# Expert tiles of a routed layer ordered by sequence, with the row scatter interleaved and a transposing load

### What does this kernel compute?

```python
def _L0_ffn_ref(x, router_w, router_b, w1, b1, w2, b2):
    logits = (x @ router_w.T + router_b) / TEMP
    topk_val, topk_idx = jax.lax.top_k(logits, K)          # K = 2 of 8 experts
    weights = jax.nn.softmax(topk_val, axis=-1)
    outs = jax.vmap(_expert_ffn, in_axes=(None, 0, 0, 0, 0))(xf, w1, b1, w2, b2)
    ...                                                    # silu(x wa) * (x wb), then w2: 128 -> 512 -> 128
    combined = (gathered * weights.reshape(-1, K, 1)).sum(axis=1)

x = x + 0.5 * _L0_ffn_ref(_layernorm(x), ...)
x = x + _L0_attn_ref(_layernorm(x), ...)                   # linear recurrence, complex diagonal
x = x + 0.5 * _L0_ffn_ref(_layernorm(x), ...)
```

### What was edited?

The table now lists whole tiles by the sequence that completes them, over all experts, and the partial tile of each expert last. Tile 0 waits for the scatters of sequence 0 alone, tile 1 for those of sequence 1, tile 9 for sequence 2, and tile 17 for sequence 3 and the padding. GpSimd issues the 16 scatters of sequence 3 two at a time behind the result scatters of tiles 0 to 7; the padding is written between the loads of tiles 4 to 12. A tile's fp16 halves come from DRAM by one transposing DMA straight into the layout that TensorE reads, four tiles deep, and its destination and weight columns by a second DMA; TensorE's transposes and VectorE's copy are gone. The preparation of the second bias (b2) stands earlier in the first layer.

```diff
@@ -31,8 +31,11 @@
 BUFS = 2
 STEP = 4
 PEEL = 6
-H0, H1 = 1, 1 + (NTILE - PEEL) // STEP
-REST = PEEL + (H1 - H0) * STEP
+ROW_PEEL, LOAD_PEEL = 10, 18
+SEGS = BATCH * NE
+WHOLE = [(TOPK * SEQ * (g + 1) - NE * (SLOT - 1) + SLOT - 1) // SLOT for g in range(BATCH - 1)]
+FIRST_OF = [0] + WHOLE
+NOWHERE = NE * NE * REG + NE - 1
 HALF = SEQ // 2
 CHUNK = 4
 NC = SEQ // CHUNK
@@ -259,9 +257,10 @@
             def peeled(t):
                 tile(t, t, lambda u: f * NTILE + t + u, lambda u, each: each * sent_before(f, t + u))
-            for t in range(PEEL):
+            steps = (NTILE - 1 - peel) // STEP
+            for t in range(peel):
                 peeled(t)
-            with eng.Fori(H0, H1) as h:
+            with eng.Fori(1, 1 + steps) as h:
                 made = {}
                 def value(step, const):
@@ -302,33 +301,42 @@
             for f in range(2):
                 sp.wait_ge(s_tab, f + 1)
-                for e in range(NE):
+                def pad(e):
                     row0 = sp.value_load(pad_i[0:1, f, e:e + 1], min_val=0, max_val=NE * REG - SLOT)
                     sp.dma_start(rows_dram[f][bass.ds(row0, SLOT), :].rearrange("(p r) w -> p r w", r=2),
                                  padrow[:, :, :]).then_inc(s_pad, 16)
-                sp.dma_start(rows_dram[f][NE * REG:NE * REG + SLOT, :].rearrange("(p r) w -> p r w", r=2),
-                             padrow[:, :, :]).then_inc(s_pad, 16)
                 def load(t, s, n, dma):
                     row0 = sp.value_load(toff_i[0:1, f, bass.ds(s, 1)], min_val=0, max_val=NE * REG)
-                    if t == 0:
+                    if t in FIRST_OF:
+                        sp.wait_ge(s_sent[FIRST_OF.index(t)], 16 * TOPK * GT * (f + 1))
+                    if t == FIRST_OF[BATCH - 1]:
                         sp.wait_ge(s_pad, 16 * (NE + 1) * (f + 1))
-                        sp.wait_ge(s_sent, 16 * TOPK * BATCH * GT * (f + 1))
-                    wait(sp, s_t, n(1 - STEP))
+                    wait(sp, s_up[HB - 1], n(1 - STEP))
+                    sp.dma_start_transpose(xt_t[:, t % STEP, :, :], halves_dram[f][bass.ds(row0, SLOT), 0:2 * P])\
+                        .then_inc(s_xt[t % STEP], 16)
                     wait(sp, s_dest, n(1 - STEP))
-                    sp.dma_start(xt[:, t % STEP, :, :],
-                                 rows_dram[f][bass.ds(row0, SLOT), :].rearrange("(p r) w -> p r w", r=2))\
-                        .then_inc(s_xt[t % STEP], 16)
+                    sp.dma_start(meta[:, t % STEP, :, :],
+                                 rows_dram[f][bass.ds(row0, SLOT), P:].rearrange("(r p) w -> p r w", p=P))\
+                        .then_inc(s_meta[t % STEP], 16)
                     expert = sp.value_load(tex_i[0:1, f, bass.ds(s, 1)], min_val=0, max_val=NE - 1)
                     wait(sp, s_act[HB - 1], n(1 - STEP))
                     sp.dma_start(bias[:, t % STEP, :].unsqueeze(1), b1g[:, bass.ds(expert, 1), :])\
                         .then_inc(s_bias[t % STEP], 16)
+                    if STEP <= t < STEP + NE:
+                        pad(t - STEP)
+                    if t == STEP + NE:
+                        sp.dma_start(rows_dram[f][NE * REG:NE * REG + SLOT, :].rearrange("(p r) w -> p r w", r=2),
+                                     padrow[:, :, :]).then_inc(s_pad, 16)
                 sp.wait_ge(s_b1u, 1)
-                expert_tiles(sp, f, load)
+                expert_tiles(sp, f, load, LOAD_PEEL)
                 for t in range(NTILE - STEP, NTILE):
                     sp.wait_ge(s_ysent[t % STEP], 32 * (sent_before(f, t) + 1))
@@ -368,27 +376,27 @@
                 ins = pool.memset(double[:, m:m + 1], float(1 << m))
             ins.then_inc(s_pool, 1)
-            def send_rows(f, g):
-                pool.wait_ge(s_slot, f * BATCH + g + 1)
-                for k in range(TOPK):
-                    if k > 0:
-                        pool.wait_ge(s_row, f * BATCH + g + 1)
-                    for t in range(GT):
-                        pool.indirect_dma_start(
-                            out=rows_dram[f], out_offset=bass.IndirectOffsetOnAxis(ap=slot_i[:, k, f, g, t:t + 1], axis=0),
-                            in_=rows[:, k, g, t, :], in_offset=None).then_inc(s_sent, 16)
+            def send_row(f, g, i):
+                k, t = i // GT, i % GT
+                if i == 0:
+                    pool.wait_ge(s_slot, f * BATCH + g + 1)
+                if i == GT:
+                    pool.wait_ge(s_row, f * BATCH + g + 1)
+                pool.indirect_dma_start(
+                    out=rows_dram[f], out_offset=bass.IndirectOffsetOnAxis(ap=slot_i[:, k, f, g, t:t + 1], axis=0),
+                    in_=rows[:, k, g, t, :], in_offset=None).then_inc(s_sent[g], 16)
             last_row = pool.to_reg(TOPK * TOK - 1)
             def take_meta(t, n, dma):
-                pool.wait_ge(s_xt[t % STEP], dma(STEP, 16))
+                pool.wait_ge(s_meta[t % STEP], dma(STEP, 16))
                 wait(pool, s_ysent[t % STEP], dma(0, 32))
                 pool.sem_inc(s_xgo, 1)
-                pool.tensor_copy(dest[:, t % STEP, :], xt[:, t % STEP, :, P])
-                pool.tensor_copy(weight[:, t % STEP, :], xt[:, t % STEP, :, P + 1]).then_inc(s_dest, 1)
+                pool.tensor_copy(dest[:, t % STEP, :], meta[:, t % STEP, :, 0])
+                pool.tensor_copy(weight[:, t % STEP, :], meta[:, t % STEP, :, 1]).then_inc(s_dest, 1)
             def send_y(f, t, n):
@@ -411,8 +420,11 @@
                     if t + 1 < NTILE:
                         take_meta(t + 1, lambda u: n(u + 1), lambda u, each: dma(u + 1, each))
                     send_y(f, t, n)
-                expert_tiles(pool, f, tile)
+                    if t < GT:
+                        send_row(f, BATCH - 1, 2 * t)
+                        send_row(f, BATCH - 1, 2 * t + 1)
+                expert_tiles(pool, f, tile, ROW_PEEL)
         @block.scalar
@@ -487,12 +499,13 @@
                 second_row(0, g)
                 for e in (2 * g, 2 * g + 1):
                     weight_high(e)
-            nc.scalar.mul(b2b[:, 1, :], b2b[:, 0, :], WS * WS).then_inc(s_b2, 1)
-            act_e.wait_ge(s_b2, 1)
-            nc.scalar.copy(b2h[:, 0, 0:NE * P], b2b[:, 1, :]).then_inc(s_b2, 1)
-            act_e.wait_ge(s_b2, 2)
-            nc.scalar.mul(b2h[:, 1, 0:NE * P], b2h[:, 0, 0:NE * P], ident[0:2, 0:1]).then_inc(s_b2, 1)
+                if g == 1:
+                    act_e.wait_ge(s_small, 16 * 12)
+                    nc.scalar.mul(b2b[:, 1, :], b2b[:, 0, :], WS * WS).then_inc(s_b2, 1)
+                    act_e.wait_ge(s_b2, 1)
+                    nc.scalar.copy(b2h[:, 0, 0:NE * P], b2b[:, 1, :]).then_inc(s_b2, 1)
+                    act_e.wait_ge(s_b2, 2)
+                    nc.scalar.mul(b2h[:, 1, 0:NE * P], b2h[:, 0, 0:NE * P], ident[0:2, 0:1]).then_inc(s_b2, 1)
             def gates(t, j, n):
                 act_e.wait_ge(s_up[j], n(1))
@@ -680,38 +704,33 @@
             def tile_table(f):
                 dve.wait_ge(s_cnt, f + 1)
...
+                counts = rank_ps[:, 128:128 + SEGS].rearrange("p (g e) -> p g e", e=NE)
+                link(V.tensor_tensor(count_i[:, :, :], counts, round_up[:, :, :], ALU.add))
+                link(V.tensor_scalar(count_i[:, :, :], count_i[:, :, :], SLOT.bit_length() - 1, None,
+                                     ALU.logical_shift_right))
+                link(V.tensor_copy(whole[:, 1:, :], count_i[:, :, :]))
+                flat = whole[:, :, :].rearrange("p g e -> p (g e)")
+                link(V.tensor_tensor(fresh[:, :], flat[:, NE:], flat[:, 0:SEGS], ALU.subtract))
+                link(V.tensor_tensor_scan(first[:, 1:], ones32[:, :], fresh[:, :], 0.0, ALU.mult, ALU.add))
+                link(V.tensor_tensor(behind[:, 0:SEGS], flat[:, 0:SEGS], first[:, 0:SEGS], ALU.subtract))
+                link(V.scalar_tensor_tensor(shift_of[:, 1:], behind[:, :], float(NE * SLOT), place[:, :],
+                                            ALU.mult, ALU.add))
+                link(V.tensor_tensor(step_of[:, :], shift_of[:, 1:], shift_of[:, 0:SEGS + 1], ALU.subtract))
                 tiles = rev_f[:, 2 * NE:]
                 def grid(a):
...
+                    return a.unsqueeze(1).to_broadcast([P, NTILE, SEGS + 1])
+                link(V.tensor_tensor(reached[:, :, :], tiles.unsqueeze(2).to_broadcast([P, NTILE, SEGS + 1]),
+                                     grid(first[:, :]), ALU.is_ge))
+                link(V.tensor_tensor(reached[:, :, :], reached[:, :, :], grid(step_of[:, :]), ALU.mult))
+                link(V.tensor_reduce(at_tile[:, :], reached[:, :, :], AX, ALU.add))
+                link(V.tensor_tensor(at_tile[:, :], at_tile[:, :], tile_row[:, :], ALU.add))
+                link(V.tensor_scalar(entry_i[:, :], at_tile[:, :], float(NE), float(NOWHERE), ALU.add, ALU.min))
+                V.tensor_tensor(pad_i[:, f, :], counts[:, BATCH - 1, :], rev_f[:, NE:2 * NE], ALU.add)
```

(108 more changed lines are left out.)

23 lines of the change are left out of this document (1 added, 22 removed).

### What did one profiled run look like?

One profiled execution on the slowest core, in us unless ns is written; L12 is line 12 of the kernel. 1 busy time (PEld: TensorE's weight loads), 2 busy tenths in 40 slices (PEclk: granted clock), 3 DMA queues, 4 the chain that ended last, 5 costly groups with the idle time before them and its releaser, 6 DMA issues.

```text
span 690.1 us, 17186 instructions
## 1 busy us (share of the span) xinstructions
PE 472.8 (69%) x4888; PEld 427.6 (62%) x4889; DVE 473.6 (69%) x1409; ACT 358.0 (52%) x798; POOL 339.1 (49%) x463
## 2 busy tenths in 40 slices
PE   2532000799999999963889962301999999999930
PEld 2422000699999999952688862200899999999930
DVE  7872882677777777779979863450777777777725
ACT  4752330477777777761433531320677777777720
POOL 1476675066555665551000765754255665556540
PEclk9999999999999999996798876555999999999965
DMA  6143432112212222105100111113211222212118
GB/s 215 40 143 97 129 132 78 41 48 60 61 50 57 60 58 56 50 13 183 62 0 1 44 40 42 51 62 97 50 52 53 59 58 58 62 53 58 40 44 323
DMA packets 42104, 49.67 MB, mean 72 GB/s; under 512 B 19458, under 2 KB 32273, under 8 KB 42069
## 3 DMA queue, kind: packets, MB, share of 16 engines
q1 hardware_dynamic: 32980, 32.30, 15.9%
q0 software_dynamic: 9088, 16.94, 7.4%
HBM read 27.47 MB, written 23.24 MB: 73 GB/s over the span
## 4 chain that ended last, share of the span: by engine, by line
issue 36%; DVE 31%; ACT 15%; PE 5%; another core or an unknown queue 4%; DMA 3%; POOL 3%; SPq 2%; ACTq 1%; DVEq 0%; POOLq 0%
DVE act L928 10%; ACT acth L507 7%; ACT gate L499 5%; POOL y L398 2%; ACT yout L517 2%; DVE actl L934 2%; DMA yin<-y 2%; DVE xt_t L921 1%; DVE w1l L721 1%; DVE xres L848 1%; PE bank L1124 1%; DVE bn L597 1%; PE bank L1125 1%; PE bank L1126 1%
## 5 line engine op out<-in xcount | busy, mean ns | idle before, releaser
L398 POOL DMA_INDIRECT y<-yout,dest x156 | 180.9, 1160 | 169.7 <-ACT yout L517 143.3
L377 POOL DMA_INDIRECT rows<-rows,slot_i x128 | 130.7, 1021 | 143.6 <-DVE slot_i L675 106.4
L1124 PE MATMUL bank<-xt_t,w1h 128*128 128x256 f16 x624 | 172.1, 276 | 5.9 <-DVE xt_t L921 5.8
L1125 PE MATMUL bank<-xt_t,w1h 128*128 128x256 f16 x624 | 172.0, 276 | 0.0
L1126 PE MATMUL bank<-xt_t,w1l 128*128 128x256 f16 x624 | 171.9, 276 | 0.0
L499 ACT ACTIVATE gate<-bank,bias 128x256 f32<-128x256 f32 x312 | 131.7, 478 | 64.9 <-PE bank L1126 64.7
L934 DVE TENSOR_TENSOR actl<-act,acth 128x512 f16<-128x512 f32 x156 | 108.6, 696 | 75.0 <-ACT acth L507 54.7
L928 DVE SCALAR_TENSOR_TENSOR act<-bank,bias,gate 128x256 f32<-128x256 f32 x312 | 137.6, 478 | 20.7 <-ACT gate L499 17.7
L507 ACT CAST acth<-act 128x512 f16<-128x512 f32 x156 | 96.4, 618 | 82.0 <-DVE act L928 44.4
L1141 PE MATMUL bank<-w2h,acth 128*128 x624 | 122.2, 222 | 0.0
L1143 PE MATMUL bank<-w2h,actl 128*128 x624 | 121.8, 219 | 0.0
(11 more groups left out here) (198 smaller groups left out, 654.1 us busy)
## 6 DMA issues: line engine op xcount, KB each, us to landing
xt<-rows SPq DMA_DIRECT2D x78, 130.0 KB
yin<-y SPq DMA_DIRECT2D x16, 512.0 KB, 4.5
wst<-in_w_t SPq DMA_DIRECT2D x8, 512.0 KB
y<-yout,dest POOLq DMA_INDIRECT x156
rows<-padrow SPq DMA_DIRECT2D x18, 130.0 KB
xres<-in_x SPq DMA_DIRECT2D x8, 256.0 KB, 3.5
wst<-in_w_t SPq DMA_DIRECT2D x8, 256.0 KB
rows<-rows,slot_i POOLq DMA_INDIRECT x128
```

The costliest lines, as they stand in the source:

```text
L377: pool.indirect_dma_start(out=rows_dram[f], out_offset=bass.IndirectOffsetOnAxis(ap=slot_i[:, k, f, g, t:t + 1], axis=0), in_=rows[:, k, g ...
L398: pool.indirect_dma_start(out=y_dram[f], out_offset=bass.IndirectOffsetOnAxis(ap=dest[:, t % STEP, r:r + 1], axis=0), in_=yout[:, t % STEP ...
L1124: T.matmul(o, w1h[:, bass.ds(at, P)], xt_t[:, t % BUFS, 0, :], start=True, stop=False)
L1125: T.matmul(o, w1h[:, bass.ds(at, P)], xt_t[:, t % BUFS, 1, :], start=False, stop=False)
```

### How fast was the old version?

| Quantity | Value |
|---|---|
| median of three runs | 698.74 us |
| profiled execution, own time / span | 692.12 us / 690.1 us |
| PE busy | 472.8 us (69%) |
| DVE busy | 473.6 us (69%) |
| ACT busy | 358.0 us (52%) |
| POOL busy | 339.1 us (49%) |
| scatter of results on POOL (L398) | x156, mean 1160 ns |
| scatter of rows on POOL (L377) | x128, mean 1021 ns |
| PE in the stretch 190 to 270 us | 80.0 us busy of 80 |
| DVE, ACT, POOL in the stretch 200 to 230 us | 22.7, 22.0, 16.7 us busy of 30 |
| mean busy share of the DMA engines, 190 to 270 us | 0.18 to 0.24 |

### What was expected?

The prediction took TensorE to bound the steady expert stage. From 698.7 us it subtracted 19 for shorter tiles and a net 5 for the starts (27 - 22), giving 674.7, forecast as 675 us, range 658 to 706.

### Faster or slower?

New time over old: 1.0143, so slower.

The kernel after takes 709.81 us (median of 10 runs, 702.01 to 714.51), the kernel before 697.42 us in the same sessions (median of 10, 695.60 to 702.16): ratio 1.0143, 95% interval [1.0100, 1.0186]. By the medians it is slower by 12 us. The ratios in this document leave out executions that fell into a slower state of the chip (two of the ten after the change), so they differ a little from the quotient of the medians; here the ratio stands for 10 us. The profiled executions have spans of 709.6 and 690.1 us, so the traces compared here stand further apart (19.5 us) than the medians.

What follows compares the result with a forecast made beforehand.

Steps and rivals of the forecast that it cites:

- What the interleaved scatters give back: Expert stage, eight tiles with two row scatters each: GpSimd needs about 6 us against 4.25, losing about 11 us a layer.
- A shorter steady tile: Steady expert stage: without its four transposes a tile takes about 4.25 us instead of 4.55, saving 19 us over 62 tiles.
- The earlier start: Start of the expert stages: first product some 15 us earlier in the second layer, perhaps 12 us in the first.
- What precedes the table: Before the expert stages: the larger tables cost little; the first layer's constants shift about 2.5 us with the b2 work.
- The transposing DMA: Tile loads: if one took 5 us in its queue, 78 tiles would take 0.45 us longer each, ending near 730 us.

### Why was the prediction wrong?

The forecast was 675 us, a gain; the kernel became 12 us slower. The main cause is that the sixteen row scatters of sequence 3, now issued by GpSimd between the result scatters of tiles 0 to 7, slow the first ten tiles of both expert stages from 4.5 to about 6.8 us each. This costs 45.3 us in the two profiles, against 37.4 us that the earlier start brings. With these scatters put back ahead of tile 0 and all else left as changed, the ten tiles took 45.6 and 45.8 us again and the kernel 690.22 us against 698.12 before, a ratio of 0.9904 [0.9868, 0.9939].

- **What the interleaved scatters give back** (priced at 11 us a layer, 22 in all). This is the term that failed most: it measured 19.4 and 25.9 us. The failed step is that only GpSimd's own time was counted, 6 us a tile against 4.25. Over the ten tiles GpSimd still waited 12.4 and 18.9 us for results, much as before (14.5 and 14.7), so its own time did not set the pace. What did is that TensorE, and with it the other engines, stalls inside accumulations while GpSimd issues indirect DMAs back to back: gaps of 11.2 and 16.3 us, where the kernel before had none. Behind the stalls the granted clock fell to 0.50 for a while (mean 0.87 and 0.86 over the ten tiles, 1.00 before), about 6 to 7 us more a layer by an estimate from the starts of the products. With fills in place of the interleaved scatters, GpSimd was occupied without a pause (though at 4.6 us a tile, not 5.5), and the ten tiles took 45.9 and 46.8 us with hardly a gap. With one scatter a tile instead of two, a load I took to fit under the tile's 4.55 us, ten tiles still took 57.1 and 57.8 us.
- **A shorter steady tile** (priced at 19 us: TensorE without its transposes, 4.25 us a tile). It measured nothing: 4.52 us before, 4.55 after. The failed step was "TensorE bounds the kernel, while VectorE, ScalarE and GpSimd have room". It rested on TensorE's busy share, which was 80 us of 80 before and is still 58.9 of 60 without the transposes, so it did not show a bound. A busy share of three quarters was read as slack, but in the kernel after, one turn of ScalarE and VectorE, each waiting in order for the other, takes 4.44 us by the timeline. With the gates ahead of the casts, which breaks that turn, the tiles behind the tenth gained only 2.4 us in one layer and 0.3 in the other, TensorE's gaps grew from 0.8 to 2.7 us in 60, and the total stayed (708.55 us). The ring explains part of the pace at most; what else holds the tiles near 4.5 us is not settled.
- **The earlier start** (priced at 27 us). Tile 0 did start behind its own sequence's scatters as forecast: table to first result tile fell by 20.2 and 17.2 us. Less the 9.9 us by which the tables come later (next point) that leaves 27.5, near the price, but two errors cancel there. In the first layer the reason was wrong too. VectorE's constants took 14.1 us where they had taken 27.0, and the forecast put their gaps down to the padding written beside them. It was the scatters: with all padding issued ahead, most of it beside the constants, and no scatter after 99.2 us, they also took 14.1 us, and with scatters beside them and no padding 28.7 us.
- **What precedes the table** ("the larger tables cost little"). The table itself grew by 1.3 us. But the bias work, moved from behind the routing stage into it, puts 3.2 us of ScalarE and 2.5 us of VectorE before the last slots, and the first table came 7.1 us later in the profile. The other kernels that have this move had it ready between 93.4 and 99.2 us against 90.8 before, so the exact price was not isolated, and that the bias work is the cause was not shown. The stretch from the first expert stage to the second table was 2.8 us longer.
- **The transposing DMA** (the way feared, at 730 us). It did not happen. Issued at 471.83 us, the first one fed TensorE at 474.59, 2.8 us later; the plain load of the kernel before, issued at 478.18, fed its transposes at 480.48, 2.3 us later. With the plain load, the transposes and the copy put back, the changed kernel took 712.34 us, a ratio of 1.0175 [1.0137, 1.0214] against 1.0143 [1.0100, 1.0186]. The Trainium skill, page "Advanced Engine Details and Errata", section "X-Bar Transpose (TRN2)", says that transposing DMAs are as fast as regular ones on this chip; at 128 KB every 4.55 us the trace agrees as far as the total can tell.

### What carries over to other kernels?

Before work is spread under a compute stage, price what it does to the engines beside it, not only whether its own engine has room: here 16 indirect DMAs between the result scatters cost the compute stage 19 to 26 us a layer, while putting them ahead of it moved its start back by only 14.6 and 8.5 us; and when they were spread thinner, one a tile, a later load also had to wait for the last of them. Separate the parts of a change: early start and the transposing load with the scatters left ahead made a faster kernel (0.9904), the whole made a slower one. And when one engine at full busy share is relieved, look for the next closed ring of waits among engines whose busy shares look low.

### What did the runs show of the hardware?

While GpSimd issues indirect DMAs without a pause, other engines can advance by single instructions, 0.7 to 1.6 us apart, with no wait in the profile that explains it. It was seen on TensorE in the expert stage of every kernel with interleaved row scatters (gaps above 0.2 us of 7.7 to 16.3 us in the first ten tiles, against 0.0 to 2.4 in the three kernels without, the 2.4 a wait for a load). It was seen on VectorE's chain of constants before the first expert stage, which takes 14.1 us when GpSimd has stopped scattering. With scatters 1.26 us apart beside it, it took 27.0 us in the kernel before (96.78 to 123.75, single operations 0.7 to 1.4 us apart, a pause of 4.7 us, and free running only 3.3 us behind the last scatter) and 28.7 us in the changed kernel with all scatters ahead, where no padding was written meanwhile:

```profile
113.63 0.15 DVE L745 TENSOR_SCALAR ex<-ex 128x1 f32<-128x1 f32 x1 [1.24 <-issue]
115.03 0.16 DVE L762 TENSOR_TENSOR radius<-ex,ex_i 128x1 f32<-128x1 f32 x1 [1.25 <-issue]
```

SyncE is slowed as well: the issue of eight padding DMAs took 23.4 us in the kernel before, beside the scatters, and 8.9 us in the kernel with the padding ahead, where the scatters had ended at 99.2 us:

```profile
98.06 8.85 SPq L307 DMA_DIRECT2D rows<-padrow  x8
```

The effect does not come at once (between 84 and 102 us VectorE ran freely beside the same scatters in the kernel before), it is not the DMA engines' load (their share was 0.30 in the slow stretch from 500 to 550 us, and 0.36 in the same stretch of the faster kernel), and fills on GpSimd do not cause it. Which shared resource it is, no run here shows.

After such a stall of TensorE the granted clock goes to its lower level: 1.00 until 503.4 us, 0.50 (1.2 of 2.4 GHz) until 510.2, with the products after the stall at half their rate.
